# New item orders per engine in an attention and feed-forward kernel, with the first feed-forward products among the last batch's late heads

## The edit

Head, batch and last batch get a list for each engine in place of one list for all. In the last batch the two scalings of heads 4 to 7 go to ScalarE. The first products H0 to H6 write to the four rotating banks in place of the score banks; the second products of the first step come ahead of the first products of the second step, the transposes of the last layer norm stand between them, and the first w2 weights are loaded and split in the last batch, in memory of their own.

```diff
@@ -38,9 +38,10 @@
 W_OF = {"P1": 0, "P2": 1, "P4": 2, "P5": 3, "P6": 4, "P7": 5, "P3": 6}
 BANK_OF = {"P1": 0, "P6": 1, "P2": 2, "P7": 1, "P5": 0, "P4": 2, "P3": 1}
 SUMS = ["U2", "C11", "U3", "C22", "V", "C21", "C12"]
+LAST_SUM = {"P6": "U2", "P2": "C11", "P7": "U3", "P5": "V", "P4": "C21", "P3": "C12"}
 NS = len(SUMS)
 NM = len(MIX)
-TURN = (1, 0, 0)
+TURNS = [(0, 0, 1), (1, 0, 0)]
 RESULTS = {(1, 0, 0): {4: 0, 6: 1}, (1, 0, 1): {3: 2}, (1, 0, 2): {3: 3, 6: 4}, (1, 0, 3): {3: 5, 6: 6}}
 POOL_LOWS = 4
 LN_EPS = 1e-5
@@ -75,8 +76,10 @@
...
 
 SCALER = ("act", "pool")
-BANKED = "XKQVTOYPB"
+LATE_HEAD = 4
+BANKED = "XKQVTOYPBH"
 RING = 4
+Y_BANKS = (3, 0)
 
 
 
@@ -90,36 +93,87 @@
...
 
-HEAD_PLAN = plan("""
-    N0 C0.0 C0.1 L0.0 L0.1 A0.0 A0.1 K0.0.0 C1.0 N1 X0 C1.1 X1 N2 K0.1.0 K0.0.1 Q0.0 K0.1.1 S0.0 N3 N4 V0.0 Q0.1
-    S0.1 S1.0 R0.0 N5 V0.1 N6 V0.2 M0.0 M0.1 V0.3 V0.4 R0.1 V0.5 N7 S1.1
-""")
-
-
-BODY_PLAN = plan("""
-    D<7 R1.0 K1.0.0 T0.0 R1.1 Q1.0 K1.1.0 T0.1 T0.2 M1.0 S2.0 S2.1 O<0 D0 P0 M1.1 R2.0 L<1.0 A<1.0 T1.0 K1.0.1
-    R2.1 O<1 T1.1 S3.0 S3.1 L<1.1 T1.2 K1.1.1 R3.0 Y<0 M2.0 A<1.1 V1.0 M2.1 V1.1 D1 P1 R3.1 T2.0 T2.1 T2.2 M3.0
-    S4.0 S4.1 R4.0 P2 D2 M3.1 R4.1 V1.2 C>0.0 Y<1 V1.3 T3.0 L>0.0 T3.1 T3.2 C>0.1 Q1.1 M4.0 V1.4 M4.1 A>0.0 P3
-    S5.0 S5.1 D3 L>0.1 V1.5 R5.0 V>0.0 T4.0 R5.1 M5.0 T4.1 T4.2 X>0 S6.0 S6.1 C>1.0 A>0.1 R6.0 V>0.1 V>0.2 K>0.0.0
-    X>1 K>0.1.0 R6.1 P4 M5.1 D4 T5.0 T5.1 C>1.1 M6.0 T5.2 S7.0 M6.1 S7.1 D5 P5 K>0.0.1 R7.0 T6.0 R7.1 Q>0.0 V>0.3
-    M7.0 T6.1 T6.2 S>0.0 S>0.1 M7.1 Q>0.1 K>0.1.1 V>0.4 R>0.0 P6 D6 T7.0 T7.1 M>0.0 T7.2 V>0.5 R>0.1 S>1.0 P7
-    M>0.1 S>1.1
-""")
-
-
-END_PLAN = plan("""
-    M1.0 R1.0 D<7 T0.0 K1.0.0 K1.1.0 T0.1 K1.0.1 T0.2 R1.1 Q1.0 S2.0 S2.1 R2.0 M1.1 O<0 P0 D0 L<1.0 T1.0 V1.0 R2.1
-    M2.0 V1.1 T1.1 M2.1 T1.2 S3.0 S3.1 O<1 D1 A<1.0 P1 L<1.1 T2.0 A<1.1 Z R3.0 T2.1 Y<0 R3.1 M3.0 K1.1.1 V1.2 M3.1
-    S4.0 T2.2 Q1.1 R4.0 S4.1 P2 G0 D2 V1.3 V1.4 T3.0 Y<1 T3.1 G1 T3.2 M4.0 S5.0 G2 M4.1 S5.1 G3 R4.1 W0.0 P3 V1.5
-    R5.0 R5.1 W0.1 D3 U0 T4.0 T4.1 T4.2 S6.0 R6.0 M5.0 S6.1 M5.1 B0 U1 W0.2 R6.1 P4 U2 W0.3 U3 T5.0 T5.1 M6.0 T5.2
-    D4 S7.0 S7.1 P5 M6.1 R7.0 T6.0 D5 T6.1 T6.2 R7.1 M7.0 U4 P6 U5 U6 W0.4 H0 T7.0 T7.1 D6 T7.2 H1 M7.1 P7 D7 H2
-    H3 H4 O0 O1 W1.0 W1.1 W1.2 L1.0 L1.1 H5 Y0 W1.3 A1.0 A1.1 H6 W1.4 Y1
-""")
+HEAD_PLAN = {
+    "pe": plan("""
+        X0 K0.0.0 X1 K0.1.0 V0.0 Q0.0 K0.0.1 V0.1 K0.1.1 S0.0 S0.1 Q0.1 V0.2 V0.3 V0.4 S1.0 V0.5 S1.1
+    """),
+    "act": plan("""
+        N0 C0.0 C0.1 X0 C1.0 N1 N2 X1 K0.0.0 C1.1 K0.1.0 V0.0 Q0.0 K0.0.1 V0.1 K0.1.1 S0.0 Q0.1 V0.2 S0.1 V0.3
+        V0.4 M0.0 S1.0 V0.5 S1.1
+    """),
+    "dve": plan("""
+        N0 C0.0 L0.0 C0.1 A0.0 L0.1 A0.1 X0 N1 N2 X1 K0.0.0 C1.0 C1.1 K0.1.0 V0.0 Q0.0 K0.0.1 V0.1 S0.0 K0.1.1
+        R0.0 V0.2 S0.1 Q0.1 V0.3 V0.4 S1.0 R0.1 S1.1 V0.5
+    """),
+    "pool": plan("""
+        L0.0 L0.1 N3 N4 N5 N6 M0.1 N7
+    """),
+}
+
+
+BODY_PLAN = {
+    "pe": plan("""
+        K1.0.0 T0.0 Q1.0 K1.1.0 T0.1 T0.2 S2.0 S2.1 O<0 K1.0.1 O<1 P0 T1.0 K1.1.1 T1.1 V1.0 S3.0 S3.1 T1.2 Y<0
+        V1.1 P1 Y<1 S4.0 T2.0 T2.1 T2.2 V1.2 S4.1 P2 T3.0 T3.1 V1.3 S5.0 T3.2 Q1.1 V1.4 S5.1 P3 V1.5 V>0.0 T4.0
+        T4.1 S6.0 X>0 S6.1 T4.2 K>0.0.0 V>0.1 P4 X>1 S7.0 V>0.2 T5.0 T5.1 K>0.1.0 T5.2 Q>0.0 S7.1 P5 T6.0
+        K>0.0.1 V>0.3 T6.1 V>0.4 S>0.0 T6.2 Q>0.1 S>0.1 K>0.1.1 P6 T7.0 T7.1 S>1.0 T7.2 V>0.5 P7 S>1.1
+    """),
+    "act": plan("""
+        T0.0 K1.0.0 Q1.0 K1.1.0 T0.1 T0.2 M1.0 K1.0.1 P0 S2.0 T1.0 S2.1 T1.1 K1.1.1 V1.0 T1.2 M2.0 S3.0 Y<0 V1.1
+        P1 Y<1 S3.1 T2.0 T2.1 T2.2 M3.0 V1.2 S4.0 P2 T3.0 T3.1 S4.1 V1.3 T3.2 Q1.1 P3 V1.4 S5.0 M4.0 V1.5 S5.1
+        V>0.0 T4.0 T4.1 X>0 T4.2 S6.0 K>0.0.0 M5.0 S6.1 X>1 P4 V>0.1 V>0.2 M6.0 T5.0 T5.1 K>0.1.0 T5.2 Q>0.0 P5
+        T6.0 S7.0 S7.1 K>0.0.1 V>0.3 T6.1 V>0.4 M7.0 T6.2 S>0.0 Q>0.1 M>0.0 K>0.1.1 P6 T7.0 S>0.1 T7.1 T7.2
+        V>0.5 S>1.0 P7 S>1.1
+    """),
+    "dve": plan("""
+        D<7 T0.0 K1.0.0 Q1.0 K1.1.0 T0.1 R1.0 R1.1 O<0 T0.2 S2.0 K1.0.1 L<1.0 S2.1 O<1 D0 T1.0 A<1.0 L<1.1 T1.1
+        K1.1.1 S3.0 R2.0 R2.1 A<1.1 V1.0 T1.2 S3.1 V1.1 R3.0 D1 R3.1 T2.0 S4.0 T2.1 T2.2 V1.2 S4.1 T3.0 D2 T3.1
+        V1.3 R4.0 R4.1 L>0.0 S5.0 T3.2 Q1.1 A>0.0 S5.1 V1.4 R5.0 D3 V1.5 L>0.1 V>0.0 T4.0 T4.1 S6.0 R5.1 X>0
+        A>0.1 S6.1 T4.2 K>0.0.0 X>1 V>0.1 R6.0 D4 V>0.2 R6.1 T5.0 T5.1 S7.0 K>0.1.0 T5.2 Q>0.0 S7.1 D5 R7.0 T6.0
+        K>0.0.1 V>0.3 S>0.0 T6.1 V>0.4 T6.2 R7.1 S>0.1 R>0.0 Q>0.1 K>0.1.1 D6 R>0.1 T7.0 T7.1 T7.2 V>0.5 S>1.0
+        S>1.1
+    """),
+    "pool": plan("""
+        D<7 M1.1 L<1.0 L<1.1 M2.1 D1 M3.1 C>0.0 C>0.1 L>0.0 M4.1 L>0.1 D3 M5.1 C>1.0 M6.1 C>1.1 M7.1 D5 M>0.1
+    """),
+}
+
+
+END_PLAN = {
+    "pe": plan("""
+        K1.0.0 S2.0 T0.0 V1.0 S2.1 T0.1 O<0 T0.2 O<1 P0 T1.0 K1.1.0 Y<0 S3.0 T1.1 K1.0.1 T1.2 Q1.0 S3.1 K1.1.1
+        Q1.1 P1 T2.0 S4.0 T2.1 S4.1 T2.2 V1.1 P2 T3.0 T3.1 V1.2 S5.0 T3.2 S5.1 Y<1 V1.3 P3 S6.0 T4.0 S6.1 T4.1
+        T4.2 V1.4 V1.5 S7.0 P4 T5.0 S7.1 T5.1 T5.2 B0 P5 H0 T6.0 T6.1 T6.2 H1 H2 P6 T7.0 T7.1 T7.2 H3 P7 H4 H5
+        H6 O0 O1
+    """),
+    "act": plan("""
+        K1.0.0 V1.0 T0.0 M1.0 T0.1 T0.2 S2.0 T1.0 P0 S2.1 K1.1.0 M2.0 Y<0 T1.1 K1.0.1 T1.2 S3.0 Q1.0 S3.1 K1.1.1
+        Q1.1 P1 T2.0 T2.1 M3.0 T2.2 V1.1 S4.0 S4.1 P2 T3.0 T3.1 M4.0 T3.2 V1.2 S5.0 M4.1 S5.1 V1.3 Y<1 P3 T4.0
+        M5.0 T4.1 T4.2 S6.0 V1.4 S6.1 V1.5 M5.1 U0 U1 P4 T5.0 M6.0 M6.1 T5.1 T5.2 S7.0 S7.1 U2 P5 U3 H0 T6.0
+        M7.0 T6.1 T6.2 M7.1 U4 U5 P6 T7.0 T7.1 T7.2 H1 H2 P7 H3 U6 H4 H5 H6
+    """),
+    "dve": plan("""
+        H0 R1.0 D<7 K1.0.0 V1.0 S2.0 S2.1 T0.0 O<0 R1.1 T0.1 L<1.0 T0.2 O<1 L<1.1 A<1.0 R2.0 R2.1 D0 T1.0 K1.1.0
+        S3.0 A<1.1 T1.1 K1.0.1 S3.1 T1.2 R3.0 Q1.0 R3.1 K1.1.1 Q1.1 D1 T2.0 T2.1 S4.0 T2.2 V1.1 S4.1 R4.0 D2
+        T3.0 T3.1 R4.1 S5.0 T3.2 V1.2 S5.1 V1.3 R5.0 S6.0 D3 R5.1 S6.1 T4.0 T4.1 T4.2 V1.4 V1.5 R6.0 R6.1 S7.0
+        D4 T5.0 S7.1 U0 T5.1 T5.2 B0 U1 R7.0 D5 U2 R7.1 T6.0 T6.1 T6.2 H1 H2 U3 D6 U4 T7.0 T7.1 T7.2 U5 H3 D7 U6
+        H4 H5 H6 O0 O1 L1.0 L1.1 A1.0 A1.1
+    """),
+    "pool": plan("""
+        D<7 M1.1 L<1.0 L<1.1 F M2.1 M3.1 D1 G0 W0.0 G1 W0.1 W0.2 G2 D3 W0.3 Z W0.4 D5 G3 W1.0 D7 W1.1 W1.2 W1.3
+        W1.4 L1.0 L1.1
+    """),
+}
 
 
 WEIGHT_PIECES = [("wk", 0), ("wq", 0), ("wv", 0), ("wk", 1), ("wq", 1), ("wv", 1), ("wo", 0), ("wo", 1)]
 POOL_PIECES = (3, 4, 5, 6, 7)
 GW = G * DH
+
+
+def scaler(item, b):
+
+    return "act" if isinstance(b, int) and b == B - 1 and item[2] >= LATE_HEAD else SCALER[item[3]]
 
...
                     x2_scratch, xt_scratch):
-    FIRST, MIDDLE, LAST = [i for i in BODY_PLAN if i[1] >= 0], BODY_PLAN, END_PLAN
+    FIRST = {eng: [i for i in items if i[1] >= 0] for eng, items in BODY_PLAN.items()}
 
     bank_of = {
-        "head": banks(HEAD_PLAN, []),
-        "first": banks(FIRST, HEAD_PLAN),
-        "middle": banks(MIDDLE, shifted(MIDDLE, -1)),
-        "last": banks(LAST, shifted(MIDDLE, -1)),
+        "head": banks(HEAD_PLAN["pe"], []),
+        "first": banks(FIRST["pe"], HEAD_PLAN["pe"]),
+        "middle": banks(BODY_PLAN["pe"], shifted(BODY_PLAN["pe"], -1)),
+        "last": banks(END_PLAN["pe"], shifted(BODY_PLAN["pe"], -1)),
     }
 
     out_rows = out.rearrange("b q d -> (b q) d")
...
         b1T = alloc(st, "b1T", [P, NE * HT])
+        w2_stage = alloc(st, "w2_stage", [P, 2, D])
+        w2s = [alloc(st, "w2s0", [P, 2, 2, D], F32R), None]
         ps = [st.enter_context(nc.psum_tensor(f"bank{i}", [P, 512], F32)) for i in range(RING)]
...
             kst[1] = a("keys1", [P, G, NK], F32R)
+            a("above_keys1", [P, P])
             vst[1] = a("values1", [P, NKT, G // 2, 4, DH], F32R)
...
+        def product_bank(g, name):
+
+            if at(g, (0, 0, 0)):
+                return ps[bank_of["last"][("H", 0, MIX.index(name))][0]]
+            return mb[BANK_OF[name]]
+
...
+        def turns(g):
+
+            return isinstance(g[1], int) and g in TURNS
 
...
-        def batches(eng, run):
-
-            run("first", FIRST, 0)
+        def batches(eng, run, name=None):
+
+            def of(plans):
+                return plans[name] if name else None
+
+            run("first", of(FIRST), 0)
             with eng.Fori(1, B - 1) as b:
-                run("middle", MIDDLE, b)
-            run("last", LAST, B - 1)
+                run("middle", of(BODY_PLAN), b)
+            run("last", of(END_PLAN), B - 1)
 
 
         @block.sync
...
             def batch(name, plan, b):
+                if name == "last":
+                    load_w2((0, 0, 0))
                 if name != "last":
...
             sp.wait_ge(in_psum["Q"], number(("Q", 0, 1, 1), B - 1))
             sp.dma_start(b2_rows, b2).then_inc(b2_loaded, 16)
-            sp.wait_ge(in_psum["S"], number(("S", 0, H - 1, 1), B - 1))
-            load_w2((0, 0, 0))
             load_w1((0, 0, 1))
+            load_w2((0, 0, 1))
             for qt in range(2):
                 store_x2(B - 1, qt)
+            load_w1((0, 0, 2))
```

(106 more changed lines are left out.)

## The program it belongs to

```python
def reference(...):
    # cross attention, D = 512
    q = layernorm(x) @ Wq; k = ctx @ Wk; v = ctx @ Wv      # 8 heads of 64
    attn = softmax(q @ k.T * 64 ** -0.5)
    x = x + tanh(g_xattn[0]) * ((attn @ v) @ Wo + bo)
    # feed-forward, every expert e for every row
    xf = layernorm(x)
    logits = rmsnorm(xf @ gate_w.T + gate_b) * rms_w
    g = max(softmax(logits / 0.5)); norm_g = g / (g + 1e-6)
    h = gelu(einsum('nd,edh->neh', xf, w1) + b1)
    y = einsum('neh,ehd->ned', h, w2) + b2
    return x + tanh(g_ffn[0]) * (y * norm_g[:, None, None]).sum(axis=1)
```

## Where the time went without the edit

| what | us |
| --- | --- |
| median of three runs | 1874.69 |
| the profiled execution: time, span | 1877.21, 1875.4 |
| TensorE busy (PE) | 1820.3 (97%) |
| VectorE busy (DVE) | 1318.5 (70%) |
| GpSimd busy (POOL) | 1191.5 (64%) |
| ScalarE busy (ACT) | 812.4 (43%) |

### One profiled run, no edit

The page is one execution under the profiler, slowest core; times in us unless marked ns, Lnnn a source line. Parts: engine busy times, 40 slices in busy tenths (PEclk is TensorE's granted clock), DMA queues, the critical chain, the costliest instruction groups (busy, mean ns, idle before and its releaser), DMA issues.

```text
span 1875.4 us, 33015 instructions
## 1 busy us (share of the span) xinstructions
PE 1820.3 (97%) x10360; PEld 1647.8 (88%) x10360; DVE 1318.5 (70%) x2244; ACT 812.4 (43%) x1570; POOL 1191.5 (64%) x904
## 2 busy tenths in 40 slices
PE   7999999999999869999999999999999999999999
PEld 7999999999999858888888888887888888888887
DVE  6777777777776766766667666668766676666657
ACT  5667666676766543322323223234223232232322
POOL 5525345252544567877777777869877777777743
PEclk9999999999999979999999999999999999999999
DMA  5101102021110213221111212113412112121111
GB/s 173 36 21 54 47 25 63 14 67 29 43 55 1 82 33 117 68 68 46 66 56 56 67 46 66 56 53 100 135 46 67 56 56 67 45 67 56 56 46 51
DMA packets 52059, 110.38 MB, mean 59 GB/s; under 512 B 13208, under 2 KB 25496, under 8 KB 52000
## 3 DMA queue, kind: packets, MB, share of 16 engines
q1 hardware_dynamic: 52000, 109.64, 18.9%
HBM read 98.61 MB, written 11.01 MB: 58 GB/s over the span
## 4 chain that ended last, share of the span: by engine, by line
PE 85%; DVE 8%; issue 3%; ACT 3%; DMA 0%; POOL 0%; DVEq 0%; SPq 0%; ACTq 0%; POOLq 0%
PE bank L696 31%; PE scores L671 28%; PE bank L547 14%; PE bank L621 4%; PE scores L611 3%; PE bank L634 3%; ACT queries L1086 2%; DVE neg_max L889 1%; DVE queries L870 1%; DVE xs L806 1%; PE bank L554 1%; DVE acc L973 1%; DVE probsT L806 1%; DVE keys L806 1%; PE scores L748 0%
## 5 line engine op out<-in xcount | busy, mean ns | idle before, releaser
L696 PE MATMUL bank<-w2s,hs 128*128 128x512 f32 x2688 | 621.0, 389 | 1.7 <-DVE acc L973 1.7
L696 PEld LDWEIGHTS bank<-w2s,hs 128*128 128x128 f32 x2688 | 504.4, 188 | 105.4 <-DVE acc L973 2.7
L671 PE MATMUL scores<-xs,w1s 128*128 128x448 f32 x2688 | 562.8, 368 | 3.6 <-DVE h_sum L952 2.6
L671 PEld LDWEIGHTS scores<-xs,w1s 128*128 128x128 f32 x2688 | 507.0, 189 | 48.9 <-DVE h_sum L952 3.9
L952 DVE TENSOR_TENSOR h_sum<-scores,h_sum 128x448 f32<-128x448 f32 x448 | 266.7, 618 | 190.5 <-PE scores L671 190.1
L973 DVE TENSOR_TENSOR acc<-bank,acc 128x512 f32<-128x512 f32 x434 | 295.2, 687 | 121.4 <-PE bank L696 112.6
L1212 ACT ACTIVATE h_full<-h_sum,b1T 128x448 f32<-128x448 f32 x256 | 170.9, 668 | 311.8 <-DVE h_sum L952 301.4
L806 DVE TENSOR_TENSOR hs<-h_full,hs 128x448 fp32r<-128x448 f32 x256 | 234.9, 918 | 54.5 <-ACT hs L1213 54.5
L1086 ACT ACTIVATE h_sum<-scores 128x448 f32<-128x448 f32 x64 | 34.9, 545 | 484.3 <-PE scores L671 484.3
L1273 POOL TENSOR_SCALAR probs<-probs,row_inv 112x750 f32<-112x750 f32 x64 | 142.3, 2224 | 143.3 <-DVE row_inv L895 143.3
L1373 POOL CAST w1s<-w_stage 128x768 fp32r<-128x768 f32 x64 | 68.7, 1074 | 169.6 <-PE scores L671 169.6
(11 more groups left out here) (118 smaller groups left out, 2124.2 us busy)
## 6 DMA issues: line engine op xcount, KB each, us to landing
w_stage<-in_L_ffn_w SPq DMA_DIRECT2D x128, 512.0 KB, 3.5
ctx_raw<-in_ctx SPq DMA_DIRECT2D x16, 376.0 KB, 3.2
ctx_raw<-in_ctx SPq DMA_DIRECT2D x14, 374.0 KB, 3.2
xa<-in_x SPq DMA_DIRECT2D x16, 224.0 KB, 2.7
xres<-in_x SPq DMA_DIRECT2D x16, 224.0 KB, 2.7
x_scratch<-xres SPq DMA_DIRECT2D x16, 224.0 KB, 2.3
xt_scratch<-yT SPq DMA_DIRECT2D x16, 224.0 KB, 2.7
x_raw<-xt_scratch SPq DMA_DIRECT2D x4, 896.0 KB, 7.2
```

What stands on the lines that cost most here:

```text
L671: mm = pe.matmul(mb[BANK_OF[name]][:, 0:TH], w1s[j % 2][:, s, W_OF[name], kc, :], xs[:, i, m, kc, :], start=n == 0, stop=n == 5)
L696: mm = pe.matmul(bank[:, :], hs[j % 2][:, s, ht, t * P:(t + 1) * P], w2s[j % 2][:, m, ht, :], start=n == 0, stop=n == 5)
```

## Timing with the edit

The kernel now needs 2.3% less time.

The changed kernel takes 1833.18 us (1830.88 to 1836.56), against 1875.11 us for the kernel before in the same comparison: ratio 0.9774, interval 0.9753 to 0.9795. It is 41.9 us faster, a little more than the range of the prediction allowed.

A forecast was written before the change was run, and what follows sets the result against it. TensorE, busy for 1820.3 of 1875.4 us, was taken to bound the kernel. From 1874.7 us, 24 us for the last batch and 5 us for head and batches came off: 1845.7 us, predicted as 1846 us, range 1834 to 1860 us.

The forecast's parts named there:

- 5 us for head and batches: Head and batches: idle time is only some 1.7 us per batch; the separate orders may win 5 us in all.
- 24 us for the last batch: Last batch to 710 us: of 15.0 + 6.5 us idle and 10.5 us slow clock, 32.0 us, about 24 come back.
- The bound: Whole kernel: TensorE is busy for 1820.3 of 1875.4 us; only its idle and slow-clock time can be won.
- The price of the clock: TensorE, 640 to 710 us: slow-clock loss is (1 - clock) times busy time, 0.20 x 35.0 + 0.26 x 13.5 = 10.5 us.
- the next limit: Tail after the change: VectorE bounds it, with x splits, sums and the maximum between two heads.
- The scaling moved to ScalarE: Last batch: ScalarE scales late heads in 0.92 us instead of GpSimd's 2.18 us, against 9.5 us of waits for that scaling.
- Products among the late heads: Last batch: products move among heads 5 to 7, as part of the attack on idle and slow-clock time; no size given.
- The second products during the layer norm: First feed-forward step: its seven second products fill the time of VectorE's layer norm, where TensorE waited 6.5 us.
- The slow way: Batches: the new order makes chains arrive 5 us late in each of seven, 35 us lost against 24 won, about 1886 us.

## Review

### Why the prediction was wrong

The prediction forecast 1846 us within 1834 to 1860 us. The measured 1833.18 us lies 0.8 us under the range. The direction and the kind of cause were right, and two terms of the sum were too small: 5 us for head and batches, which measured 15.8 us, and 24 us for the last batch, which measured 30.5 us. In place of 29 us the profiled kernels gained 46.3 us up to the end of the second feed-forward step and 44.3 us over the whole span; by the medians of all runs it is 41.9 us.

**The main cause.** TensorE has the same products and stands still less, because the new item orders give it other products to run while it would have waited for a chain of other engines. In the last batch runs with products moved back show this. In the batches the runs show only that the orders bring the gain: there the waits fell from 9.9 to 1.1 us in six batches, and with the old orders of head and batch put back alone the kernel took 1850.0 us against 1833.2 us and a batch 81.1 us again. In the last batch with the first two steps the idle time fell from 24.4 to 3.5 us, and the time at half clock from 30.7 to 3.4 us. That stretch went from 144.9 to 114.4 us.

**The bound.** The prediction took TensorE's idle and slow-clock time as all there is to win. That was right but for some busy time in head and batches, told below: 97% busy became 99%, with 10360 products in both.

**Head and batches, forecast at 5 us: this term failed.** They gave 15.8 us: 0.6 in the head, 3.1 in the first batch and 12.1 in six batches of the loop (81.1 to 79.1 us each). The prediction had the right bound before it, 1.7 us idle in a batch, and took a third of it without a reason. The old order, which repeats in every batch, left the same two waits of 1.1 and 0.6 us in each of six batches, and the new one removed both. The busy time fell too, by 0.45 us a batch at an unchanged granted clock of 1.00, which idle time does not price; why it fell stays open.

**The last batch, forecast at 24 of 32 us.** The price of the clock held: 10.5 us was worked out as (1 - clock) times the busy time, and TensorE's busy time fell by 120.5 - 110.9 = 9.6 us, with 3.4 us of half clock left. What failed is the share: VectorE was named as the next limit that would keep 8 us, but after the change it is busy for 87.4 of 114.4 us and the waits put down to it are 2.0 us. Of the 30.5 us, 2.8 us at most are idle time between 600 and 640 us that the prediction had counted with the batches; they do not close the gap.

**The scaling moved to ScalarE, named first among the causes: the weight was wrong.** It was taken from the largest row, 9.5 us of waits for GpSimd's scaling. In the kernel before, that move alone won 3.4 us (1.3 to 5.3), and TensorE then waited 5.8 us for ScalarE. Undone in the changed kernel it cost 4 us by the medians and 6.4 us by the trace of the last batch and the steps behind it, with 0.6 us of waits for the scaling. The row named the last link of a chain, and a faster link left most of the wait.

**Products among the late heads.** With the first products H0 to H3 behind the heads the kernel took 1837.1 us, and with two value products moved ahead as well 1842.0 us. This part is worth 9 us by the medians (7 us by the ratios, 9.8 us by the trace), more than the scaling. The prediction named such moves but gave them no size of their own.

**The second products during the layer norm.** The 6.5 us wait for the layer norm went, as forecast. What is left there is a wait of 1.0 us ahead of the second products, for VectorE's sum behind the output projection. But the part that needs just these products is small: with the first products of the next step in their place TensorE waited 2.5 us for their weights, and another 2.6 us through a weight load that the later transposes held up. That kernel took 1838.9 us, with runs from 1835.9 to 1843.1 us.

**What stays open.** With these three parts undone together the kernel took 1851.4 us, 15.6 us slower by the ratios, 20.2 us by the spans and 18.1 us by the trace from the last batch to the fourth step, against the 30.5 us won there. What gives the other 12 us was not tried alone. One candidate is when GpSimd has the first weights ready. GpSimd's first mixing and TensorE's first product, before and then after:

```profile
640.75 2.09 POOL L1353 TENSOR_TENSOR x_mix<-x_raw 128x896 f32<-128x896 f32 x1 [4.34 <-issue]
675.76 2.61 PE L671 MATMUL scores<-xs,w1s 128*128 128x448 f32 x6 [0.91 <-POOL w1s L1387]
```

```profile
615.04 2.11 POOL L1455 TENSOR_TENSOR x_mix<-x_raw 128x896 f32<-128x896 f32 x1 [0.96 <-issue]
637.62 2.55 PE L747 MATMUL bank<-xs,w1s 128*128 128x448 f32 x6 [0.18 <-issue]
```

Counted from the start of the last batch's list, the weights come after 53.2 instead of 75.6 us. Of these 22 us about 10 are the earlier start of the mixing (30.7 instead of 40.7 us), and about 5 the scaling, since with it back on GpSimd the weights came after 58.1 us. In the batches the runs do not tell apart whether one shared list could do as well: two moves within it made a batch 87.0 us long, and the new places with one order for TensorE, VectorE and ScalarE 95.1 us.

**The slow way.** A batch order in which the chains arrive late was given a loss of 5 us a batch. It did not come in the change. With two moves in the shared list of the kernel before a batch grew by 5.8 us, close to that size but by another way: its three longest waits were for splits of values and queries and for the layer norm, not for the chain of score, maximum, exponent, scale and transpose that the prediction had described. That the sizes agree is luck.

### What to carry to other kernels

A wait names the engine that came last, not the cause: before a link is made faster, ask what independent work the waiting engine could have, since here a faster link won 3.4 us of a 9.5 us row, while the whole change took 20.9 us of idle time out of the same stretch. In a loop take every wait of one iteration times the iterations as winnable until a reason speaks against it. When engines work through their queues in order, try a list for each engine (it came with 79.1 us a batch against 81.1 us for one list), and change an order only with the whole period in view: two moves in the one list cost 37 us.

### What the hardware showed beyond that

**The clock falls behind idle time, and here cost about half as much as that did.** Of the 30.5 us won in the last batch 20.9 us were idle time and 9.6 us busy time. Before, the granted clock fell to half (1.2 GHz) in three stretches, 30.7 us in all, in the wait of 5.4 us for probs, just after one of 1.9 us for att_sum, and in the one of 6.5 us for the layer norm. With only waits of 1 us or less around it, one stretch of 3.4 us was left, from 636.7 us, soon after the 0.9 us wait that ended at 634.4 us. But equal waits do not always bring it. In the middle of the feed-forward every one of the 11 traces, one of each kernel that ran, has waits of about 0.85 and 1.75 us, about 4.4 us apart; two of them (with the old batch order, and with first products and value products moved) have 3.4 us at half clock behind these waits, and the other nine have none. So a difference of 1.7 us between two spans can come from this alone. The Trainium skill, in "TensorE: Matmul & The Clock Gate", section "Part 1: The HAM clock gate", says that the gate follows how busy the engine has recently been; the traces agree in direction, as every fall in the changed kernel and the one before stood in a wait or within 2.4 us behind one.

**VectorE stands still while GpSimd works on some operations.** Near the end of the changed kernel a VectorE instruction on 128x7 values took 2.27 us, and the same took 0.69 us in the trace of the kernel before. VectorE and GpSimd after, in order of time, start and duration first:

```profile
1800.60 1.05 DVE L1132 TENSOR_SCALAR gate_small<-gate_small 128x7 f32<-128x7 f32 x1
1801.68 0.20 DVE L1133 RECIPROCAL gate_small<-gate_small 128x7 f32<-128x7 f32 x1
1801.92 2.27 DVE L1134 TENSOR_TENSOR gate_small<-gate_small 128x7 f32<-128x7 f32 x1
```

```profile
1800.59 1.04 POOL L1500 CAST w2s<-w_stage 128x1024 fp32r<-128x1024 f32 x1 [3.65 <-DMA w_stage<-in_L_ffn_w]
1801.81 2.37 POOL L1503 TENSOR_TENSOR w2s<-w_stage,w2s 128x1024 fp32r<-128x1024 f32 x1 [0.18 <-POOL w2s L1500]
```

Each long one ends within 0.03 us of GpSimd's end: 1801.65 with 1801.63 and 1804.19 with 1804.18. The RECIPROCAL beside GpSimd's second instruction took 0.20 us and was not held. TensorE then waits 1.98 us, until 1805.2 us, for a sum, and these are the 2 us that the end gives back.

This wait does not come from the change. It stands in five of the 11 traces, among them the kernel before with only the late scaling moved, and is missing in the other six, five of which are variants of the changed kernel. Less than a tenth of a microsecond decides. The kernel before:

```profile
1847.15 0.17 DVE L1047 TENSOR_SCALAR gate_small<-gate_small 128x7 f32<-128x7 f32 x1
1847.22 1.04 POOL L1398 CAST w2s<-w_stage 128x1024 fp32r<-128x1024 f32 x1 [3.73 <-DMA w_stage<-in_L_ffn_w]
1847.35 0.20 DVE L1048 RECIPROCAL gate_small<-gate_small 128x7 f32<-128x7 f32 x1
1847.59 0.69 DVE L1049 TENSOR_TENSOR gate_small<-gate_small 128x7 f32<-128x7 f32 x1
```

In all six traces without the wait VectorE's TENSOR_SCALAR starts with GpSimd's CAST or up to 0.07 us ahead of it, and takes 0.17 us; its TENSOR_TENSOR is then held only to the end of the CAST. In all five with the wait it starts 0.01 to 0.07 us behind the CAST and takes 0.99 to 1.05 us, and the TENSOR_TENSOR falls behind the start of GpSimd's next instruction of 2.4 us. Two spans can differ by 2 us for this reason alone. In the last batch before, a split of x took 4.52 us while GpSimd scaled, mixed and prepared weights without a pause; after the change six of the seven such splits took 1.07 to 1.09 us. The Trainium skill, in "SBUF — State Buffer", section "SBUF: two separate sides", states that these two engines share a pair of ports that one instruction holds to its end; the ends that coincide agree with it.
